# Another order for the side tasks of attention in a fused attention and expert kernel

## The edit

Only PLAN is changed: the same tasks stand in other lines, and in part in another order. The distances, in lines, from c_slots.k to c_norm_apply.k+1 in it:

| k | before | after |
|---|---|---|
| 1 | 5 | 15 |
| 2 | 7 | 15 |
| 3 | 8 | 8 |
| 4 | 10 | 5 |
| 5 | 10 | 7 |

Among the front tiles, c_slots.6 comes before them instead of in their second line, c_top2.7, c_slots.7 and c_scatter.7 each stand one line (a quarter of a tile) later, r_tiles and r_gates where they stood. The diff, cut to the stretches around halves 1, 2, 4 and the end:

```diff
-c_norm.2 w_store.10 m_mix.6.0 c_slots.1
--
-m_mix.6.1 c_scatter.1 w_load.12 a_rotary.4
+a_norm_apply.4 c_slots.1
+a_turn.4.0 c_turn.2.0
+a_norm.5 a_qkv.4.0 c_project.2.0 w_split.10 a_qkv.4.1 a_turn.4.1
+a_qkv.4.2
+c_scatter.1 a_qkv.4.3 w_load.12
+a_norm_apply.5 a_squares.4 w_split.11
+a_turn.5.0
+c_turn.2.1 a_v.4
+c_project.2.1 c_norm.2 a_rotary.4 w_store.10
+w_load.13 w_store.11 w_split.12
+w_store.12
 a_scale.4
-a_qkv.5.0
-a_qkv.5.1 a_pack_q.4 a_pack_k.4 c_norm_apply.2
-a_turn.5.1 a_q.4.0
...
+w_split.13 w_load.14 a_qkv.5.0
+w_store.13 a_qkv.5.1
+a_turn.5.1 w_load.15
+c_norm_apply.2 m_mix.6.0 a_pack_q.4
...
-a_q.5.3 c_slots.2 w_split.16 w_store.15
-a_k.5.0
-w_load.17
-c_turn.3.1 w_split.17
-c_project.3.1 a_k.5.1 c_scatter.2 c_norm.3 w_store.16
-w_load.18
-w_store.17
+a_rotary.5 c_slots.2
+w_split.16 m_mix.6.2 a_scale.5
+-
+w_store.16
+c_scatter.2 a_pack_q.5 c_rms.3
+a_pack_k.5 a_q.5.0
+w_split.17 w_load.18 c_rms_apply.3
+a_q.5.1 w_store.17 a_q.5.2
+-
+w_split.18 a_q.5.3 a_k.5.0 w_load.19
+c_turn.3.0 w_load.20
+c_project.3.0 w_store.18 w_split.19 w_load.21
+c_turn.3.1
+c_project.3.1 a_k.5.1 w_store.19 c_norm.3
+-
 c_norm_apply.3
...
-c_slots.4 w_split.28 a_q.7.1 w_load.29 c_scatter.4
-a_q.7.2 c_rms_apply.5
-a_q.7.3
...
+w_store.28 a_q.7.3 c_slots.4 w_split.29
 a_k.7.0
-a_k.7.1 c_turn.5.0 w_load.30 w_split.29
-c_project.5.0 w_store.28
-c_turn.5.1 w_store.29
--
-c_project.5.1 c_norm.5 w_load.31 w_split.30 w_load.32
--
-c_norm_apply.5
+a_k.7.1 w_load.30 c_turn.5.1
+c_project.5.1 c_scatter.4 w_store.29 w_split.30
+w_store.30 c_norm.5
+w_load.31 c_norm_apply.5
+-
 c_rms.6
--
-c_turn2.5.0 w_split.31
+c_turn2.5.0
...
-c_logits.7.1 c_top2.7
+c_logits.7.1
+c_top2.7
 -
 c_slots.7
--
 -
 r_tiles.0
 r_gates.0
 -
 -
-c_scatter.7
-r_half.0
+-
+c_scatter.7 r_half.0
```

More of the change, by code:

```diff
@@ L92 @@
 a_norm.0 a_norm_apply.0 a_turn.0.0 a_qkv.0.0 a_qkv.0.1 a_turn.0.1 a_qkv.0.2 a_qkv.0.3 a_squares.0 a_v.0 a_rotary.0 a_scale.0 a_pack_q.0 a_pack_k.0 a_q.0.0 a_q.0.1 a_q.0.2 a_q.0.3 a_k.0.0 a_k.0.1
-a_norm.1 a_norm_apply.1 m_mix.2.0
+m_mix.2.0 a_norm.1 a_norm_apply.1
 a_turn.1.0
@@ L96 @@
 a_qkv.1.2 a_qkv.1.3 a_squares.1
-w_load.0 a_v.1 m_mix.2.1
+a_v.1 m_mix.2.1 a_rotary.1
 -
-a_rotary.1
+w_load.0
 -
-a_scale.1 w_load.1 m_mix.2.2 a_pack_q.1
+a_scale.1 m_mix.2.2 a_pack_q.1
 -
@@ L104 @@
 -
-a_q.1.0 a_q.1.1 w_split.0
-a_q.1.2 a_q.1.3
+a_q.1.0 a_q.1.1
+a_q.1.2 w_split.0 a_q.1.3
 a_k.1.0 a_k.1.1
-w_load.2
--
-c_rms.0
-m_mix.2.3 c_rms_apply.0 a_norm.2
--
-c_turn.0.0 a_norm_apply.2 a_norm.3
--
[L115 to L125, removed]
--
-a_scale.2
-w_split.3 a_pack_q.2 a_qkv.3.0
-w_load.4 a_qkv.3.1 c_logits.0.0
@@ L130 @@
[L130 to L133, removed]
--
[L135 to L138, removed]
--
--
-c_slots.0 w_split.5 a_pack_q.3
+-
+-
+-
+w_load.1 c_rms.0 c_rms_apply.0 m_mix.2.3 a_norm.2
+-
+c_turn.0.0
+a_norm_apply.2 c_project.0.0 w_split.1
+-
+a_turn.2.0 c_turn.0.1
+a_norm.3 a_qkv.2.0 c_project.0.1
+w_load.2 c_norm.0
+c_norm_apply.0 a_qkv.2.1
+w_load.3 a_turn.2.1
@@ new lines @@
+a_qkv.2.2 a_norm_apply.3
+a_qkv.2.3
+a_squares.2 a_turn.3.0
+w_split.2 a_v.2 c_turn2.0.0
+a_rotary.2 w_load.4 m_mix.4.0
+w_split.3 a_scale.2 m_mix.4.1 w_load.5
+a_qkv.3.0
+a_qkv.3.1
+c_logits.0.0 a_pack_q.2
+c_turn2.0.1 w_split.4 a_pack_k.2 a_turn.3.1
+a_qkv.3.2 c_logits.0.1
+c_top2.0 a_q.2.0 w_split.5 w_store.4 a_q.2.1
+a_qkv.3.3 w_store.5 c_slots.0
+a_squares.3
+a_q.2.2
+a_q.2.3 a_v.3
+w_load.6 a_k.2.0 a_k.2.1
+m_mix.4.2
+a_rotary.3 a_scale.3
+w_load.7 w_split.6
+a_pack_q.3 m_mix.4.3
+a_pack_k.3
@@ L142 @@
 c_rms.1
 -
-w_split.6 m_mix.4.2 a_pack_k.3
-a_q.3.0 w_store.5 a_q.3.1 c_rms_apply.1
--
--
[L148 to L153, removed]
--
[L155 to L170, removed]
-c_norm.2 w_store.10 m_mix.6.0 c_slots.1
--
-m_mix.6.1 c_scatter.1 w_load.12 a_rotary.4
-a_scale.4
-a_qkv.5.0
-a_qkv.5.1 a_pack_q.4 a_pack_k.4 c_norm_apply.2
-a_turn.5.1 a_q.4.0
[L178 to L185, removed]
--
-a_pack_q.5 a_k.4.1
@@ L188 @@
[L188 to L196, removed]
-a_q.5.3 c_slots.2 w_split.16 w_store.15
-a_k.5.0
-w_load.17
-c_turn.3.1 w_split.17
-c_project.3.1 a_k.5.1 c_scatter.2 c_norm.3 w_store.16
-w_load.18
-w_store.17
+c_rms_apply.1 w_load.8 a_q.3.0 w_store.6
+w_split.7
+c_scatter.0 w_store.7
+c_turn.1.0
+a_q.3.1 c_project.1.0
@@ new lines @@
+w_load.9 c_turn.1.1
+a_q.3.2 w_split.8 a_q.3.3 w_store.8
+c_project.1.1
+w_load.10 c_norm.1 a_k.3.0 a_k.3.1
+-
+-
+c_norm_apply.1
+c_turn2.1.0 w_split.9
+c_logits.1.0
+c_rms.2 c_turn2.1.1 c_rms_apply.2 a_norm.4
+-
+w_load.11 w_store.9 c_logits.1.1
+-
+c_top2.1
+-
[8 more added lines that the diff above has]
+c_project.2.1 c_norm.2 a_rotary.4 w_store.10
@@ new lines @@
+w_load.13 w_store.11 w_split.12
+w_store.12
+a_scale.4
+w_split.13 w_load.14 a_qkv.5.0
+w_store.13 a_qkv.5.1
+a_turn.5.1 w_load.15
+c_norm_apply.2 m_mix.6.0 a_pack_q.4
+c_turn2.2.0 a_qkv.5.2
+a_pack_k.4 w_split.14 a_qkv.5.3 a_squares.5
+w_split.15 w_load.16 w_store.14 c_logits.2.0 m_mix.6.1 a_q.4.0
+c_turn2.2.1 a_v.5
+c_logits.2.1 a_q.4.1 a_q.4.2
+w_load.17 c_top2.2 a_q.4.3 a_k.4.0 w_store.15
+a_k.4.1
+a_rotary.5 c_slots.2
+w_split.16 m_mix.6.2 a_scale.5
+-
+w_store.16
+c_scatter.2 a_pack_q.5 c_rms.3
@@ L204 @@
+a_pack_k.5 a_q.5.0
[7 more added lines that the diff above has]
+c_project.3.1 a_k.5.1 w_store.19 c_norm.3
+-
 c_norm_apply.3
 -
+c_turn2.3.0 w_split.20 w_store.20
 c_rms.4
[L207 to L219, removed]
--
[L221 to L227, removed]
-w_load.24
[L229 to L232, removed]
@@ L233 @@
-c_logits.4.0
-w_split.25
-a_k.6.1
--
[L237 to L241, removed]
--
-w_load.28 w_store.26
-c_top2.4 c_rms.5 w_store.27
-c_slots.4 w_split.28 a_q.7.1 w_load.29 c_scatter.4
-a_q.7.2 c_rms_apply.5
-a_q.7.3
+c_logits.3.0 w_split.21
+m_mix.6.3 c_rms_apply.4 w_load.22 a_norm.6
+c_turn2.3.1 w_store.21
+c_logits.3.1
+a_norm_apply.6 c_turn.4.0 w_split.22
+-
+c_top2.3 a_turn.6.0 c_project.4.0
+a_norm.7 a_qkv.6.0
@@ new lines @@
+a_qkv.6.1 c_slots.3 a_turn.6.1 c_scatter.3 w_store.22
+a_qkv.6.2 a_norm_apply.7 c_turn.4.1
+w_load.23 a_qkv.6.3 a_squares.6 a_v.6 c_project.4.1 w_split.23
+-
+w_store.23
+w_load.24
+c_norm.4 a_rotary.6
+a_scale.6
+c_norm_apply.4 a_pack_q.6
+a_turn.7.0
+a_qkv.7.0
+a_qkv.7.1
+a_turn.7.1
+a_qkv.7.2
+c_turn2.4.0 a_qkv.7.3 w_load.25 a_pack_k.6 a_squares.7
+a_q.6.0 w_split.24
+a_q.6.1
+a_q.6.2 a_v.7 w_store.24 w_split.25
+a_q.6.3 a_k.6.0
+a_k.6.1 w_store.25
+c_logits.4.0 a_rotary.7
+-
+w_load.26 c_turn2.4.1 a_scale.7
@@ L248 @@
+a_pack_q.7 w_split.26
+-
+-
+w_load.27 c_rms.5 a_pack_k.7 a_q.7.0
+w_split.27
+-
+w_load.28
+w_store.26 a_q.7.1 c_rms_apply.5 c_logits.4.1
+a_q.7.2 w_split.28
+c_turn.5.0 w_load.29
+w_store.27 c_top2.4 c_project.5.0
+w_store.28 a_q.7.3 c_slots.4 w_split.29
 a_k.7.0
-a_k.7.1 c_turn.5.0 w_load.30 w_split.29
-c_project.5.0 w_store.28
-c_turn.5.1 w_store.29
--
-c_project.5.1 c_norm.5 w_load.31 w_split.30 w_load.32
--
-c_norm_apply.5
-c_rms.6
--
-c_turn2.5.0 w_split.31
-c_logits.5.0
--
-c_turn2.5.1 c_rms_apply.6
@@ L262 @@
[L262 to L267, removed]
--
[L269 to L272, removed]
--
[L274 to L278, removed]
+a_k.7.1 w_load.30 c_turn.5.1
+c_project.5.1 c_scatter.4 w_store.29 w_split.30
+w_store.30 c_norm.5
+w_load.31 c_norm_apply.5
+-
+c_rms.6
+c_turn2.5.0
+c_logits.5.0
+c_rms_apply.6 c_turn2.5.1 w_split.31
+w_load.32
+c_logits.5.1 c_top2.5
@@ L279 @@
+c_turn.6.0 w_split.32
+w_load.33 c_slots.5
+c_scatter.5 c_project.6.0
+c_turn.6.1
+c_project.6.1 w_store.31 w_split.33 w_load.34
+c_norm.6 w_store.32 w_store.33
+-
+w_load.35
+c_norm_apply.6
+-
+-
+x_load.0
+-
+w_split.34 w_store.34 c_turn2.6.0
+-
+w_split.35 c_logits.6.0 w_store.35
 c_turn2.6.1
-w_store.34 w_store.35
-x_load.0 c_logits.6.1 c_top2.6 x_load.1
-x_turn.0
+c_logits.6.1
+x_load.1 c_top2.6 x_turn.0
+c_slots.6
 x_turn.1
 -
-c_rms.7
-c_slots.6 c_rms_apply.7
--
+-
+c_rms.7 c_scatter.6
+c_rms_apply.7
@@ L294 @@
 c_turn.7.1
-c_project.7.1 c_scatter.6 c_norm.7 c_norm_apply.7
+c_project.7.1
+c_norm.7 c_norm_apply.7
+-
 -
```

## The program it belongs to

```python
h = einsum('bhid,oi,od->bho', x, weighted_sum, weight)          # m_mix
h = concatenate([h, txt], axis=1)                               # 4 x 1024 x 256
# attention: 16 query heads, 4 key heads, head width 16, causal
n = layernorm(h)                                                # a_norm, a_norm_apply
q, k, v = split(n @ ternary(w_qkv).T)                           # a_turn, a_qkv
q, k = rotary(rms_norm(q)) * gain, rotary(rms_norm(k))          # a_squares, a_rotary, a_scale
y = softmax(mask(q @ k.T / 4)) @ v                              # the matmul stream
h = h + rms_norm(y) @ ternary(w_proj).T                         # c_rms, c_turn, c_project
# experts
n = layernorm(h)                                                # c_norm, c_norm_apply
top_p, top_i = top_k(softmax(n @ Wr), 2)                        # c_turn2, c_logits, c_top2
routed = sum_e gate[:, e] * (gelu(n @ Wfc[e] + bfc[e]) @ Wproj[e] + bproj[e])
out = h + (gelu(n @ Wfc_s + bfc_s) @ Wproj_s + bproj_s) + routed
```

## The kernel as it stood

| | before |
|---|---|
| median of 3 runs | 1149.2 us (1148.5 to 1149.34) |
| the profiled execution, its own time | 1148.94 us |
| span of its profile | 1147.1 us |
| TensorE busy | 1064.9 us, 93% of the span |
| VectorE busy | 723.5 us, 63% |
| ScalarE busy | 598.2 us, 52% |
| GpSimd busy | 221.9 us, 19% |
| mean granted TensorE clock | 0.974 of full |
| first matmul of the shared expert's second layer (L1743) | at 553.0 us |

### One profiled run, no edit

How to read it: one execution, slowest core, us unless ns; L and a number is a source line. 1 busy time by engine, 2 the same in 40 slices (tenths; PEclk the granted TensorE clock), 3 DMA queues, 4 the chain that set the end, 5 groups by cost and what they waited for, 6 DMA issues and landing times.

```text
span 1147.1 us, 28391 instructions
## 1 busy us (share of the span) xinstructions
PE 1064.9 (93%) x10050; PEld 749.4 (65%) x10051; DVE 723.5 (63%) x1526; ACT 598.2 (52%) x1042; POOL 221.9 (19%) x281
## 2 busy tenths in 40 slices
PE   6359999999997898999999999999999999999995
PEld 4135444545453343433789989989989899888894
DVE  6456686877785878774666645455454454456675
ACT  0135788677876887888655432323323323334441
POOL 1112131313403161312302000000000000001775
PEclk9579999999999999999999999999999999999998
DMA  8011122333334344546787411111111111113675
GB/s 299 19 37 56 37 93 75 111 129 120 115 105 172 98 166 130 184 136 211 268 292 257 139 46 46 46 55 46 46 46 55 46 46 48 43 39 95 200 214 159
DMA packets 77899, 129.78 MB, mean 113 GB/s; under 512 B 8432, under 2 KB 47856, under 8 KB 77680
## 3 DMA queue, kind: packets, MB, share of 16 engines
q1 hardware_dynamic: 71664, 111.75, 29.5%
q0 software_dynamic: 6144, 16.79, 4.4%
HBM read 77.25 MB, written 51.25 MB: 112 GB/s over the span
## 4 chain that ended last, share of the span: by engine, by line
PE 76%; POOL 8%; issue 5%; DVE 5%; ACT 4%; DMA 2%; POOLq 0%; DVEq 0%; SPq 0%; ACTq 0%
PE ps L1743 21%; PE ps L1763 19%; PE ps L1681 10%; PE ps L1667 6%; PE ps L1586 5%; POOL wts L903 5%; PE ps L1663 3%; ACT wts L975 3%; PE ps L1603 2%; PE ps L1598 2%; PE ps L1712 2%; POOL xs_d L884 2%; DMA xs_d<-wts,posi 1%; PE ps L1690 1%; PE ps L1609 1%
## 5 line engine op out<-in xcount | busy, mean ns | idle before, releaser
L975 ACT ACTIVATE wts<-ps 128x1024 f32<-128x1024 f32 (+3 forms) x384 | 292.2, 816 | 55.5 <-PE ps L1667 54.1
L994 ACT ACTIVATE work<-ps,bfc_t 128x256 f32<-128x256 f32 x344 | 143.9, 469 | 288.9 <-PE ps L1743 288.8
L1743 PE MATMUL ps<-work,wts 128*128 128x256 f16 (+1 forms) x2688 | 291.7, 265 | 0.3 <-issue 0.2
L1743 PEld LDWEIGHTS ps<-work,wts 128*128 (+1 forms) x2688 | 250.2, 98 | 33.4 <-issue 1.4
L1763 PE MATMUL ps<-wts,work 128*128 (+1 forms) x2280 | 256.6, 273 | 0.0
L1763 PEld LDWEIGHTS ps<-wts,work 128*128 128x128 f16 x2280 | 221.2, 98 | 24.8
L1681 PE MATMUL ps<-wts 128*32 128x512 f32 (+3 forms) x1536 | 165.3, 503 | 0.0
L903 POOL DMA_INDIRECT wts<-ys_d,work x64 | 63.4, 991 | 456.2 <-DMA ys_d<-stage 437.0
L1447 DVE TENSOR_TENSOR work<-work 128x512 f16<-128x512 f32 x192 | 130.9, 692 | 13.6 <-ACT work L1005 8.5
L1429 DVE COPY work<-ps 128x1024 f16<-128x1024 f16 x52 | 35.9, 690 | 158.1 <-PE ps L1712 154.2
L1667 PE MATMUL ps<-wts 64*128 64x512 f16 (+3 forms) x768 | 122.5, 335 | 7.0 <-ACT wts L975 6.6
(11 more groups left out here) (186 smaller groups left out, 1065.8 us busy)
## 6 DMA issues: line engine op xcount, KB each, us to landing
wl_d<-split SPq DMA_DIRECT2D x32, 512.0 KB, 5.1
wts<-wl_d SPq DMA_DIRECT2D x32, 512.0 KB, 7.1
ys_d<-stage SPq DMA_DIRECT2D x35, 256.0 KB, 2.0
wts<-x SPq DMA_DIRECT2D x16, 512.0 KB, 3.9
stage<-L_ffn_Wfc SPq DMA_DIRECT2D x16, 512.0 KB, 4.6
stage<-L_ffn_Wproj SPq DMA_DIRECT2D x16, 512.0 KB, 4.7
work<-xs_d SPq DMA_DIRECT2D x31, 256.0 KB, 2.6
fs_d<-wts SPq DMA_DIRECT2D x8, 512.0 KB, 3.0
```

The source lines that it names most:

```text
L975: act.activation(pbuf[:, u % 4, :, 0:w], ps[:, 2 * (u % 2):2 * (u % 2) + 2, 0:w], ACT.Exp, scale=HD ** -0.5).then_inc(e_done, 1)
L994: ins = act.activation(G[:, j, :], ps[:, v, a * TS:(a + 1) * TS], ACT.Gelu_apprx_tanh, bias=bfc_t[:, bass.ds(e * FJ + j, 1)], scale=1.0 / WS)
L1743: ins = pe.matmul(ps[:, v, a * TS + cols.start:a * TS + cols.stop], wts[:, bass.ds(w + (wpart * PART + o), P)], XT[:, s, 2 * xpart + c, co ...
```

## Measured

About level: a run takes 0.39% less time than it did.

| | before | new order |
|---|---|---|
| median of 19 runs | 1148.86 us (1146.77 to 1151.06) | 1144.16 us (1140.45 to 1148.37) |
| ratio, 95% interval | | 0.9961 (0.9951 to 0.9972) |
| span of the profiled execution | 1147.1 us | 1140.5 us |
| attention, from its first exponent's start to its last one's | 73.8 to 550.8, 477.0 us | 73.0 to 539.2, 466.2 us |
| first matmul of the shared expert's second layer | 553.0 us | 541.4 us |

The new order is 4.7 us faster. Attention alone is 10.8 us shorter in the profiled execution, and some of that is given back behind it.

A forecast was written before the change was run, and what follows sets the result against it. Until the shared tiles, attention's matmul stream was taken to set the time, losing it where VectorE stalls for scatters. Regaining 10.6 us less 3 us gave about 8 us, so 1141 us, 1131 to 1150 in 8 of 10.

The forecast's parts named there:

- The stops of attention, 10.6 us, come back: TensorE's idle 365 to 370 and 435 to 440 us plus 2.0 us of slow clock, blamed on c_norm_apply.2 and .3, nearly all return.
- Five lines behind the slots of half 4 cost TensorE 3 us: At c_norm_apply.5, moved from 10 lines behind c_slots.4 to 5, VectorE waits some 9 us and TensorE loses 3 us.
- The quarter of a tile at the last half costs nothing: Slots of the last half, a quarter tile later, run beside a busy TensorE; counted as zero.
- The sum: Over the whole kernel: 10.6 us regained less 3 us lost is about 8 us, giving 1141 us.
- The way to a slower time: Behind c_slots.2 and at c_slots.4, two 5 us stops with 2 us clock drops cost 14 us: 1153 us; chance of slower 0.15.

## Review

### Why the prediction was right in direction and too high in size

The main cause of the measured outcome is that the new order takes VectorE's wait for the scatters off TensorE's path. VectorE waits since the norm of a half overwrites the buffer from which the half before is still being scattered, and TensorE stops for what stands behind that norm on VectorE. With that wait removed (the scatters read rows that nobody overwrites) and the order left alone, the kernel before took 1140.57 us, and the new order with the same removal 1140.48 us; attention shrank from 477.0 to 466.5 us in the first, while the new order had it at 466.2 us by itself. In the profiled execution the new order gains 10.8 us in attention and loses 4.4 us to a later stop, which makes 6.4; the median over all runs gained 4.7 us.

- *The stops of attention, 10.6 us, come back, since both distances grow to 15 lines.* The size was about right: attention became 10.8 us shorter, with the new loss of the next point already in it. The tasks were named wrongly, by one half. In VectorE's timeline one cast of row slots stands for each half, and counting them shows that TensorE's first stop (5.3 us, up to 370 us) was the norm of half 3 behind the scatter of half 2, and the second (3.6 us, up to 439 us) the norm of half 4 behind that of half 3. So the reason given holds for the first stop alone: the second norm stands 8 lines behind its slots in both orders, and its wait went because the work in these lines grew, which the prediction did not count. That it came back is luck. With the scatter wait taken away in the order before, 1.46 us of this stop remained, so it was not all the scatter's; and the slow stretch behind it (a clock of 0.76 from 440 to 445 us, 1.2 us of work) was not counted. The norm of half 2, which the prediction held for the first stop, cost nothing: put three lines later, its own wait fell from 2.96 to 0.40 us and the time stayed (1149.6 us); put five lines later, the kernel became slower (1152.6 us). Moving the norm of half 3 one line, behind VectorE's copy of a sum that TensorE needs, took away the stop of 5.3 us, but the median time fell only to 0.9989 (0.9977 to 1.0002) of before: in its profile TensorE met VectorE again soon after, for up to 2.6 us, and the second stop was still there.
- *Five lines behind the slots of half 4 cost TensorE 3 us.* The direction was right, the size was not. The wait did turn up (none for a scatter there before, 3.27 us after, where about 9 were forecast), but TensorE lost 1.49 us, at the transposes that read the result. The estimate took five lines for 6 us of cover; here they took 15.32 less 3.27, 12.1 us. The misnamed half is behind that: the 12.3 us for ten lines were those of half 5, while the ten lines of half 4 took 22.2 us in the kernel before (from 469.93 to 492.16 us). A line lasts as long as the work that stands in it.
- *The quarter of a tile at the last half costs nothing.* This is the step that failed outright: the term was put at nothing, and it cost 4.4 us in the profiled execution. The last six weight loads wait until the last scatter has landed. They took 13.2 us from the first issue to the last landing (615.80 to 629.02 us); in the kernel before, TensorE came for them 14.5 us behind the first issue, with the scatter a quarter of a tile later 11.7 us behind it. So TensorE stops 2.70 us ahead of the first routed tile, and its next 48 matmuls take 1.68 us longer (7.08 against 5.40). With the three tasks of the last half (choice of experts, slots, scatter) put back alone the kernel took 1140.54 us, 3.6 us less than the new order. With them moved alone, the kernel before became 1.7 us slower at the median (1150.12 us). That a busy TensorE stood beside the tasks said nothing of the deadline behind them.
- *The sum.* About 8 us were forecast; 10.8 less 4.4 makes 6.4 in the profiled execution (6.6 by its span), and the median of all runs gained 4.7. Two errors partly cancel here: attention gained 10.8 us where 7.6 were forecast, and behind it 4.4 us were lost where nothing was. So the sum of the profiled execution (6.4 against 7.6) came nearer than its terms did, and that is luck too. The 19 runs of the new order lie 7.9 us apart, the 5 with the three late tasks put back 1.5 us; no trace of a slow one shows where the new order loses more than in the profiled execution.
- *The way to a slower time*, two new stops of 5 us each in attention, did not occur: from 100 us on, no wait of TensorE for VectorE in attention is longer than 1.49 us.

The Trainium skill, "DMA: Bandwidth & Descriptors", section "Rules for kernel authors", advises to issue a DMA early, compute, and wait on its semaphore late. The traces agree. From the slot cast to the norm that the landing of the scatter released it took 17.9 and 20.7 us at the two stops of the kernel before, and 15.3 and 15.4 us at the two waits left in the new order; of these VectorE waited for 6.45, 2.08, 3.27 and 1.22 us, and the rest was covered by the work between.

### What to carry to other kernels

Where a task overwrites a buffer that a slow DMA still reads, the wait is charged to everything that stands behind the task on its engine, above all to what TensorE is owed soon; put such a task behind that debt and as much of the engine's other work as covers the landing, and count the cover in us of the work between, not in lines. A wait behind which nothing is owed soon costs nothing: one of 2.96 us, cut to 0.40, left the time as it was. Before a DMA is let go later, look for the deadline at the end of what it releases, even where all engines are busy beside it. And tie a wait in the trace to its task by counting a mark that occurs once for each unit, before the sum is built on it.

### What was not expected of the hardware

TensorE's clock fell after short stops, too: 2.70 us of nothing ahead of the first routed tile were followed by a stretch at 0.66 (630 to 635 us) and by 48 matmuls in 7.08 us instead of 5.40, while after a stop of 1.35 us, with the scatter waits taken away, the same 48 took 5.41 us. The length of a stop alone does not tell, though. With the slot tasks of halves 1 and 2 moved down to their norms, a stop of 1.42 us in attention was followed by 0.66 over 5 us; with the norm of half 3 one line later, a stop of 3.23 us was followed by 1.00 over 5 us. After the 5 us stop of the kernel before, the granted clock was 0.59 over the next 5 us, so most of that stretch ran at the lower of the two levels of 1.2 and 2.4 GHz (0.5 and 1.00). The Trainium skill, "TensorE: Matmul & The Clock Gate", section "Part 1: The HAM clock gate (the "warmup" mystery)", says that the throttled state is the default and activity releases it. The trace agrees with the release: the stretch at 0.66 holds 4.76 us of matmuls, and from 635 us on the clock is 1.00. The price of the stop ahead of the first routed tile was 1.68 us over the stop itself.
